# A gated recurrence: the state's low part by one scan instruction, (z-1)*h on VectorE, and ScalarE's large copies in halves

## The chip, the cores and the metric

The kernel runs on the 8 cores of one Trainium2 chip. Every core computes its own 8th of the batch and none speaks to another. The metric is the device time in microseconds (us) of the slowest core. Four engines do the work: TensorE (PE in the profile; its weight loads are PEld), VectorE (DVE), ScalarE (ACT) and, at the start only, GpSimd (POOL). SyncE issues the DMA transfers.

## What is computed

A gated recurrent unit over T = 64 steps for a batch of 128 sequences with 256 features, conditioned on a second input, with the input added to the output:

```
vz, vr, vh = cond @ C_z + b_z, cond @ C_r + b_r, cond @ C + b
for t in 0..63:
    z  = sigmoid(x[t] @ W_z + h @ U_z + vz)
    r  = sigmoid(x[t] @ W_r + h @ U_r + vr)
    hh = tanh   (x[t] @ W   + (r * h) @ U + vh)
    h  = (1 - z) * h + z * hh
    out[t] = x[t] + h
```

All of it is float32, 256 features in and out. Step t+1 needs h of step t, so the 64 steps are a chain.

## The kernel before

**Layout.** Each core has B = 16 sequences. Features lie on the 128 partitions in NC = 2 halves, so a value of one step is a tile of 128 x 32 (2 halves x 16 sequences). The steps are cut into chunks of 16; the gate sums of a chunk lie in one PSUM bank for each of the gates R, Z, H (`pre`), two chunks in turn. What does not depend on h (x @ W, with v copied in first) is added into these banks for the next chunk by matmuls of 256 columns (line 354, `project`), which are spread as fillers over the steps of the current chunk.

**Precision.** A float32 operand of the recurrent product is a sum of a high and a low f16 part. U is `u_hi + u_lo`, the state (times 2^12) is `h_hi + h_lo`, and r*h is `rh_hi + rh_lo`. Each gate gets hi*hi, lo*hi and hi*lo, four matmuls of 128x128 weights each. `frames` holds `rh_hi`, `h_hi` and `h_lo` with zeros beside them, so that most matmuls can be 48 columns wide (line 324); the ones that need the newest value are 16 columns wide (line 316).

**Guessing.** The high part need not be exact: the low part is the exact value less the high part. So the kernel makes `r_guess` and `hh_guess` from sums that lack the low parts (lines 332, 558, 533), takes `h_hi` and `rh_hi` from them early, and sends only the low parts through the late path. `guess_sums` are copies of four steps' sums (line 488).

**One step, in the order in which each engine has it.** The order is written out by hand in one block for each engine, and engines wait for each other by semaphores.

- VectorE (nearly all of it by the helper `combine`, line 629): `rh` = r*h; `rh_lo` = rh - rh_hi; `s` = keep*h, where keep = 1-z; `q_guess` = z*hh_guess; `h_hi` = s + q_guess (written to `frames`); `hi_less_s` = h_hi - s; `q` = z*hh; `h_lo` = q - hi_less_s (to `frames`); the new h (`h_all`) = s + q; `rh_hi` = r_guess*h_hi. At some steps a piece of `x_lo` (line 687) or the output of four steps (line 642) follows.
- ScalarE: r (line 524, to PSUM), keep (528), z (529), hh_guess (533), hh (544, a tanh, to PSUM), r_guess (558). Between hh and r_guess of steps 0, 1, 3 and 13 of a chunk stands a large copy of 512 elements a partition: v into a bank of the next chunk (`seed`, line 474) or x into `x_hi` (line 466).
- TensorE: the H sums from rh_hi (guess, hi, lo), one filler, the four of `rh_lo`, the other fillers, then from h_hi the R guess, R hi, R lo and Z hi, then R with `h_lo`, then Z lo and Z with `h_lo`.

Of the kernel before, what the change touches and what calls it, by code (L numbers as in the profile page):

```python
# [23 lines left out]
ALU = mybir.AluOpType  # L24
# [9 lines left out]
NC = 2  # L34
# [11 lines left out]
F32_BIAS, F32_ONE, F32_EXPONENT, F32_SIGN = 127, 1 << 23, 255 << 23, -(1 << 31)  # L46
# [5 lines left out]
HI_HI, LO_HI, HI_LO = range(3)  # L52

# [10 lines left out]
def gated_recurrence(nc, x, small, u_all, w_all, c_all, out):  # L64
# [4 lines left out]
    with ExitStack() as ctx:  # L69
# [27 lines left out]
        OF_U, OF_SUM, BACK, MINUS_BACK = range(4)  # L97
        scales = sb("scales", [P, 4, 3], I32)
# [17 lines left out]
        s, q, q_guess = sb("s", [P, NC, B]), sb("q", [P, NC, B]), sb("q_guess", [P, NC, B])  # L116
        hi_less_s = sb("hi_less_s", [P, NC, B])
        x_plus_s = sb("x_plus_s", [P, NC, B])

        FRAMED = ("rh_hi", "h_hi", "h_lo")  # L120
        frames = sb("frames", [P, len(FRAMED), NC, FRAME], F16)
        framed = {name: frames[:, i] for i, name in enumerate(FRAMED)}
        rh_hi, h_hi, h_lo = (framed[name][:, :, EDGE:EDGE + B] for name in FRAMED)
# [7 lines left out]
        hh = hh_ps[:, 0:NC * B].rearrange("p (m b) -> p m b", m=NC)  # L131
# [146 lines left out]
        def _(sp):  # L278
# [20 lines left out]
        def _(pool):  # L299
            nc.gpsimd.memset(frames[:], 0.0).then_inc(frames_ready, 1)  # L300

# [4 lines left out]
            pool.wait_ge(scales_ready, 4)  # L306
# [4 lines left out]
        def _(pe):  # L311
# [15 lines left out]

            def times_u_guess(t, g, name):
# [133 lines left out]
        def _(act):  # L462
            def take_x_hi(c):

                act.wait_ge(x_loaded[c], 16)
                nc.scalar.copy(chunk_of(x_hi, c), chunk_of(x_sb, c)).then_inc(x_hi_ready, 1)  # L466

            def seed(c, g):
# [30 lines left out]
            act.wait_ge(scales_ready, 4)  # L499
# [11 lines left out]
            seed(0, R)  # L511
            back = []
# [232 lines left out]
```

## Time and profile before

| what | value |
|---|---|
| time of 3 runs | median 149.52 us (149.44 to 149.64) |
| the profiled execution: its time | 149.62 us |
| the profiled execution: span of the slowest core, core 3 | 147.8 us (cores: 145.5 to 147.8) |
| mean granted TensorE clock, core 3 | 0.965 |
| busy, share of the span | PE 93%, PEld 75%, DVE 76%, ACT 51%, POOL 2% |

The span runs from the first to the last instruction of a core; what is outside it is 1.8 us here. The rows are of core 3, the slowest. A timeline row gives the start of an instruction and its time, both in us; a matmul group "x4" stands at the start of its first. One step of the recurrence is read from one `rh` to the next.

### The profile page before, as it was taken

What the parts mean: (1) busy time and instruction counts of PE and PEld (TensorE: products, weight loads), DVE (VectorE), ACT (ScalarE), POOL (GpSimd) and SP (SyncE); (2) the same over time, 40 slices, a digit from 0 to 9 for tenths busy, and PEclk for the clock granted to TensorE, in tenths of its full rate; (3) what the DMA queues carried; (4) which work ended last, traced back from release to release, by engine and by line L of the source; (5) the groups of instructions that cost most, each with busy time, mean ns of one, the idle gap of its engine ahead of it and who ended that gap; (6) DMA issues with size and microseconds to landing.
All of it is one profiled execution on the core that took longest, in us unless ns stands there. A gap on an engine that the chain in (4) does not pass through costs nothing.

```text
span 147.8 us, 7218 instructions; the slowest of 8 cores (145.5 to 147.8 us)
## 1 busy us (share of the span) xinstructions
PE 137.5 (93%) x2967; PEld 111.5 (75%) x2967; DVE 112.6 (76%) x680; ACT 76.1 (51%) x430; POOL 3.5 (2%) x7
## 2 busy tenths in 40 slices
PE   7579999999999999999999999999999899998982
PEld 2268998878888878788888788888887667776661
DVE  0543738888787888888788888887887878787873
ACT  3034346655555576555546566554545454545451
POOL 1007000000000000000000000000000000000000
PEclk9965599999999999999999999999999999999999
DMA  4998000000000020000000100000000100000100
GB/s 120 220 279 297 11 0 4 9 4 0 4 4 0 7 75 0 4 7 0 7 4 0 71 9 0 7 4 7 0 4 4 73 4 4 0 4 0 62 4 18
DMA packets 2913, 4.94 MB, mean 33 GB/s; under 512 B 704, under 2 KB 832, under 8 KB 2880
## 3 DMA queue, kind: packets, MB, share of 16 engines
q1 hardware_dynamic: 2880, 4.48, 9.8%
q8 instruction: 23, 0.38, 1.1%
q14 instruction: 10, 0.08, 0.2%
HBM read 3.43 MB, written 1.05 MB: 30 GB/s over the span
## 4 chain that ended last, share of the span: by engine, by line
PE 80%; DVE 7%; DMA 4%; ACT 3%; issue 2%; SPq 1%; DVEq 0%
PE pre L324 25%; PE pre L354 18%; PE pre L316 17%; PE r_ps L332 9%; PE hh_ps L332 5%; DMA c_raw<-c 4%; PE pre L365 3%; DVE rh L629 2%; DVE rh_lo L629 2%; PE hh_ps L373 2%; ACT r_ps L524 2%; DVE frames L629 1%; PE r_ps L373 1%; SPq L280 1%; ACT x_hi L466 0%
## 5 line engine op out<-in xcount | busy, mean ns | idle before, releaser
L324 PE MATMUL pre<-frames,u_hi 128*128 128x48 f16 x1008 | 60.3, 183 | 0.0
L324 PE MATMUL pre<-frames,u_lo 128*128 128x48 f16 x756 | 48.7, 183 | 0.0
L324 PEld LDWEIGHTS pre<-frames,u_hi 128*128 128x128 f16 x1008 | 43.2, 96 | 0.0
L324 PEld LDWEIGHTS pre<-frames,u_lo 128*128 128x128 f16 x756 | 32.4, 96 | 0.0
L544 ACT ACTIVATE hh_ps<-pre 128x32 f32<-128x32 f32 x64 | 11.7, 182 | 23.1 <-PE pre L316 21.2
L558 ACT ACTIVATE r_guess<-r_ps 128x32 f32<-128x32 f32 x62 | 12.2, 198 | 15.2 <-PE r_ps L332 15.2
L524 ACT ACTIVATE r_ps<-pre 128x32 f32<-128x32 f32 x63 | 11.5, 182 | 15.8 <-PE pre L316 14.4
L316 PE MATMUL pre<-rh_lo,u_hi 128*128 128x16 f16 x252 | 16.3, 173 | 3.1 <-DVE rh_lo L629 2.8
L316 PEld LDWEIGHTS pre<-rh_lo,u_hi 128*128 128x128 f16 x252 | 10.4, 96 | 10.9 <-DVE rh_lo L629 8.8
L332 PEld LDWEIGHTS r_ps<-frames,u_hi 128*128 128x128 f16 x248 | 10.5, 96 | 10.5 <-DVE frames L629 4.1
L629 DVE SCALAR_TENSOR_TENSOR rh<-r_ps,h_all 128x32 f32<-128x32 f32 x63 | 12.0, 191 | 7.5 <-ACT r_ps L524 6.5
L332 PE MATMUL r_ps<-frames,u_hi 128*128 128x48 f16 x248 | 16.6, 185 | 1.1 <-DVE frames L629 0.5
L332 PE MATMUL hh_ps<-frames,u_hi 128*128 128x48 f16 x248 | 16.9, 186 | 0.2 <-DVE frames L629 0.2
L316 PE MATMUL pre<-frames,u_hi 128*128 128x16 f16 x252 | 16.2, 173 | 0.0
L629 DVE SCALAR_TENSOR_TENSOR frames<-r_guess,frames 128x32 f16<-128x32 f32 x62 | 11.9, 192 | 4.2 <-ACT r_guess L558 1.2
L354 PE MATMUL pre<-x_lo,w_hi 128*128 128x256 f32 x48 | 14.8, 353 | 0.0
L354 PE MATMUL pre<-x_hi,w_lo 128*128 128x256 f32 x48 | 14.0, 347 | 0.0
L354 PE MATMUL pre<-x_hi,w_hi 128*128 128x256 f32 x48 | 13.8, 355 | 0.0
L629 DVE SCALAR_TENSOR_TENSOR rh_lo<-rh,frames 128x32 f16<-128x32 f32 x63 | 12.1, 192 | 2.2
L629 DVE SCALAR_TENSOR_TENSOR frames<-q,hi_less_s 128x32 f16<-128x32 f32 x62 | 11.9, 192 | 2.1
L629 DVE SCALAR_TENSOR_TENSOR frames<-s,q_guess 128x32 f16<-128x32 f32 x62 | 11.9, 192 | 2.1
L528 ACT ACTIVATE keep<-pre 128x32 f32<-128x32 f32 x63 | 12.4, 197 | 2.2
(60 smaller groups left out, 201.3 us busy)
## 6 DMA issues: line engine op xcount, KB each, us to landing
x_sb<-x_t SPq DMA_DIRECT2D x4, 256.0 KB, 8.5
u_raw<-u SPq DMA_DIRECT2D x3, 256.0 KB, 3.7
c_raw<-c SPq DMA_DIRECT2D x3, 256.0 KB, 6.2
w_raw<-w SPq DMA_DIRECT2D x3, 256.0 KB, 7.7
out<-y_sb SPq DMA_DIRECT2D x3, 256.0 KB, 2.1
out<-y_sb SPq DMA_DIRECT2D x1, 192.0 KB, 2.1
out<-y_sb SPq DMA_DIRECT2D x1, 48.0 KB, 1.5
small_sb<-small SPq DMA_DIRECT2D x1, 19.0 KB, 5.6
```

Of the source, the lines that this page charges most:

```text
L280: sp.dma_start(u_raw[:, g], u_all[g]).then_inc(u_loaded[g], 16)
L316: mm = nc.tensor.matmul(sums(t, g)[:, m], weights[:, g, k, m * P:(m + 1) * P], moving[:, k], start=False, stop=last and k == NC - 1, skip_ ...
L324: mm = nc.tensor.matmul(out_wide, weights[:, g, k, m * P:(m + 1) * P], framed[name][:, k, part], start=False, stop=False, skip_group_check ...
L332: mm = nc.tensor.matmul(out_wide, u_hi[:, g, k, m * P:(m + 1) * P], framed[name][:, k, part], start=False, stop=False, skip_group_check=True)
L354: mm = nc.tensor.matmul(chunk_sums(c, g, m), weights[:, g, k, m * P:(m + 1) * P], chunk_of(moving, c)[:, :, k], start=False, stop=False, s ...
L365: return nc.tensor.matmul(bank[:], zero.to_broadcast([P, P]), zero.to_broadcast([P, 512]), start=True, stop=True)
L373: mm = nc.tensor.matmul(v_ps[g][:, m], c_raw[:, g, k, m * P:(m + 1) * P], cond_t[:, k], start=(g != H and m + k == 0), stop=(k == NC - 1), ...
L524: nc.scalar.activation(r, sums(t, R), ACT.Sigmoid, scale=back_r).then_inc(r_ready, 1)
L528: nc.scalar.activation(keep[:], sums(t, Z), ACT.Sigmoid, scale=minus_back_z).then_inc(gates_ready, 1)
L544: nc.scalar.activation(hh, sums(t, H), ACT.Tanh, scale=back_h).then_inc(hh_ready, 1)
L558: nc.scalar.activation(r_guess[:].rearrange("p m b -> p (m b)"), guess_sums(t + 1, R), ACT.Sigmoid, scale=back_r).then_inc(r_guess_ready, 1)
L629: return nc.vector.scalar_tensor_tensor(out=place, in0=a, scalar=scale, in1=b, op0=ALU.mult, op1=op)
```

## The change

1. **The low part by a scan.** `hh` is no longer written to PSUM but to every second element of a new tile `terms` in SBUF (128 x 2 x 16 x 2); beside each hh lies `s_less_hi` = s - h_hi. A tile `factors` of the same form holds 0 and z*2^12 in turn. `tensor_tensor_scan` computes state = factor*state + term from element to element over the 64 interleaved elements; so each first element gives hh, and each second one z*2^12*hh + (s - h_hi), which is `h_lo`. The result goes as f16 to a new tile `row`, from which TensorE reads every second element (`h_lo_row`). `q` and the new h are still made, after it. z*2^12 (`z_state`) is one more VectorE instruction in a step.
2. **(z-1)*h on VectorE.** ScalarE's keep is dropped; VectorE makes `minus_s` = (z-1)*h between `rh` and `rh_lo`, and signs are turned where s was used.
3. **VectorE's order.** `rh_hi` goes ahead of the new h, and no longer waits for it. `rh` waits for the old h as well as for r. The output of one step is made in each step (`finish`, between h_hi and s_less_hi) in place of four steps' at once, and x_lo in eight pieces of 64 elements in place of four of 128.
4. **ScalarE's copies.** From chunk 2 on, `seed` and `take_x_hi` copy 256 elements at a time, at steps 15, 0, 1, 3, 4, 5 and 12, 13 of a chunk, and stand after r_guess. The three seeds of chunk 1 stand ahead of step 0, and x_hi of chunk 1 right after z of step 0.
5. **TensorE's order.** Z lo goes ahead of the wait for `h_lo`, two fillers instead of one stand ahead of `rh_lo`, and the fillers come in another order.

The core of the diff (the semaphore counts follow the new number of instructions):

```diff
-        keep = sb("keep", [P, NC, B])
+        factors = sb("factors", [P, NC, B, 2])
+        terms = sb("terms", [P, NC, B, 2])
+        z_state, hh, s_less_hi = factors[:, :, :, 1], terms[:, :, :, 0], terms[:, :, :, 1]
...
+        row = sb("row", [P, EDGE + NC * B + EDGE, 2], F16)
+        scanned = row[:, EDGE:EDGE + NC * B]
+        h_lo_row = row[:, :, 1]
...
-        hh = hh_ps[:, 0:NC * B].rearrange("p (m b) -> p m b", m=NC)
...
-                project(todo, products[:1])
+                project(todo, products[:2])
                 pe.wait_ge(rh_lo_ready, t)
                 times_u(t, H, u_hi, rh_lo, last=True).then_inc(hh_summed, 1)
-                project(todo, products[1:])
+                project(todo, products[2:])
...
                 times_u_framed(t + 1, Z, u_hi, "h_hi")
+                times_u_framed(t + 1, Z, u_lo, "h_hi")
                 pe.wait_ge(h_lo_ready, t + 1)
                 times_u(t + 1, R, u_hi, h_lo, last=True).then_inc(r_summed, 1)
-                times_u_framed(t + 1, Z, u_lo, "h_hi")
-                times_u_framed(t + 1, Z, u_hi, "h_lo").then_inc(z_summed, 1)
+                times_u_h_lo(t + 1, Z).then_inc(z_summed, 1)
...
-                if t:
-                    nc.scalar.activation(keep[:], sums(t, Z), ACT.Sigmoid, scale=minus_back_z).then_inc(gates_ready, 1)
...
-            def rh_low(t):
+            def rh_low_and_minus_s(t):
+                h_old = h_all[:, t - 1]
+                dve.wait_ge(h_made, h_count(t - 1))
                 dve.wait_ge(r_ready, t)
-                combine(rh[:], r, h_all[:, t - 1], ALU.mult).then_inc(rh_made, 1)
+                combine(rh[:], h_old, r, ALU.mult).then_inc(rh_made, 1)
+                dve.wait_ge(gates_ready, z_count(t))
+                nc.vector.scalar_tensor_tensor(out=minus_s[:], in0=z[:], scalar=1.0, in1=h_old, op0=ALU.subtract,
+                                               op1=ALU.mult).then_inc(s_made, 1)
                 dve.wait_ge(rh_made, rh_count(t))
                 combine(rh_lo[:], rh[:], rh_hi[:], ALU.subtract).then_inc(rh_lo_ready, 1)
...
-                dve.wait_ge(gates_ready, keep_count(t))
-                combine(s[:], keep[:], h_old, ALU.mult).then_inc(s_made, 1)
                 dve.wait_ge(gates_ready, hh_guess_count(t))
                 z_times(q_guess[:], hh_guess[:]).then_inc(s_made, 1)
+                nc.vector.tensor_single_scalar(z_state, z[:], STATE, ALU.mult).then_inc(h_made, 1)
                 dve.wait_ge(s_made, q_guess_count(t))
-                combine(h_hi[:], s[:], q_guess[:], ALU.add).then_inc(h_made, 1)
+                combine(h_hi[:], q_guess[:], minus_s[:], ALU.subtract).then_inc(h_made, 1)
+                finish(t - 1)
                 dve.wait_ge(h_made, h_hi_count(t))
-                combine(hi_less_s[:], h_hi[:], s[:], ALU.subtract).then_inc(h_made, 1)
-
+                combine(s_less_hi, minus_s[:], h_hi[:], ALU.subtract, scale=-1.0).then_inc(h_made, 1)
+
+                dve.wait_ge(h_made, s_less_hi_count(t))
                 dve.wait_ge(hh_ready, t + 1)
-                z_times(q[:], hh).then_inc(h_made, 1)
-                dve.wait_ge(h_made, q_count(t))
-                combine(h_lo[:], q[:], hi_less_s[:], ALU.subtract).then_inc(h_lo_ready, 1)
-                combine(h_new, s[:], q[:], ALU.add).then_inc(h_made, 1)
-
-                dve.wait_ge(h_made, h_count(t))
+                nc.vector.tensor_tensor_scan(scanned.rearrange("p kb two -> p (kb two)"),
+                                             factors[:].rearrange("p k b two -> p (k b two)"),
+                                             terms[:].rearrange("p k b two -> p (k b two)"),
+                                             0.0, ALU.mult, ALU.add).then_inc(h_lo_ready, 1)
+                combine(q[:], z_state, hh, ALU.mult).then_inc(h_made, 1)
                 dve.wait_ge(r_guess_ready, t)
                 combine(rh_hi[:], r_guess[:], h_hi[:], ALU.mult).then_inc(rh_made, 1)
+                dve.wait_ge(h_made, q_count(t))
+                combine(h_new, q[:], minus_s[:], ALU.subtract).then_inc(h_made, 1)
```

**VectorE, one step.** The rows below are the built program's order of instructions; the words in brackets are the semaphores that are waited for ahead of an instruction. An instruction holds one wait itself. Where there are two, the first named is a waiting instruction of its own that stands ahead, and the last named is the one in the instruction. `row` is the scan's output; what is written to `terms` is s_less_hi, and to `factors` z*2^12. Before:

```order
L629 SCALAR_TENSOR_TENSOR rh<-r_ps,h_all 128x32 [waits r_ready]
L629 SCALAR_TENSOR_TENSOR rh_lo<-rh,frames 128x32 [waits rh_made]
L629 SCALAR_TENSOR_TENSOR s<-keep,h_all 128x32 [waits gates_ready]
L629 SCALAR_TENSOR_TENSOR q_guess<-z,hh_guess 128x32 [waits gates_ready]
L629 SCALAR_TENSOR_TENSOR frames<-s,q_guess 128x2x16 [waits s_made]
L629 SCALAR_TENSOR_TENSOR hi_less_s<-frames,s 128x32 [waits h_made]
L629 SCALAR_TENSOR_TENSOR q<-z,hh_ps 128x32 [waits hh_ready]
L629 SCALAR_TENSOR_TENSOR frames<-q,hi_less_s 128x2x16 [waits h_made]
L629 SCALAR_TENSOR_TENSOR h_all<-s,q 128x32
L629 SCALAR_TENSOR_TENSOR frames<-r_guess,frames 128x2x16 [waits r_guess_ready,h_made]
```

Now, the same step (the scan is the row of line 717):

```order
L663 SCALAR_TENSOR_TENSOR rh<-h_all,r_ps 128x32 [waits r_ready,h_made]
L671 SCALAR_TENSOR_TENSOR minus_s<-z,h_all 128x32 [waits gates_ready]
L663 SCALAR_TENSOR_TENSOR rh_lo<-rh,frames 128x32 [waits rh_made]
L663 SCALAR_TENSOR_TENSOR q_guess<-z,hh_guess 128x32 [waits gates_ready]
L708 TENSOR_SCALAR factors<-z 128x32
L663 SCALAR_TENSOR_TENSOR frames<-q_guess,minus_s 128x2x16 [waits s_made]
L681 SCALAR_TENSOR_TENSOR y_sb<-h_all,x_sb 128x32
L663 SCALAR_TENSOR_TENSOR terms<-minus_s,frames 128x32 [waits h_made]
L717 SCALAR_TENSOR_TENSOR row<-factors,terms 128x64 [waits hh_ready,h_made]
L663 SCALAR_TENSOR_TENSOR q<-factors,terms 128x32
L663 SCALAR_TENSOR_TENSOR frames<-r_guess,frames 128x2x16 [waits r_guess_ready]
L663 SCALAR_TENSOR_TENSOR h_all<-q,minus_s 128x32 [waits h_made]
```

The instruction that takes r and the one that takes hh each had one wait; each now has a separate waiting instruction for r or hh ahead of it. The two that made h_lo from hh are one, and rh_hi, which had two waits, has one.

**TensorE, from the R guess to the next H guess, at step 2.** Line 332 (before) and 362 (now) is the guess. Before:

```order
L332 MATMUL r_ps<-frames,u_hi 128x48 [waits h_made,guess_seeded0]
L332 MATMUL r_ps<-frames,u_hi 128x48 x3
L324 MATMUL pre<-frames,u_hi 128x48 x4
L324 MATMUL pre<-frames,u_lo 128x48 x4
L324 MATMUL pre<-frames,u_hi 128x48 x4
L316 MATMUL pre<-frames,u_hi 128x16 [waits h_lo_ready]
L316 MATMUL pre<-frames,u_hi 128x16 x3
L324 MATMUL pre<-frames,u_lo 128x48 x4
L324 MATMUL pre<-frames,u_hi 128x48 x4
```

Now:

```order
L362 MATMUL r_ps<-frames,u_hi 128x48 [waits h_made,guess_seeded0]
L362 MATMUL r_ps<-frames,u_hi 128x48 x3
L340 MATMUL pre<-frames,u_hi 128x48 x4
L340 MATMUL pre<-frames,u_lo 128x48 x4
L340 MATMUL pre<-frames,u_hi 128x48 x4
L340 MATMUL pre<-frames,u_lo 128x48 x4
L332 MATMUL pre<-row,u_hi 128x16 [waits h_lo_ready]
L332 MATMUL pre<-row,u_hi 128x16 x3
L352 MATMUL pre<-row,u_hi 128x48 x4
```

The four matmuls of Z lo moved from behind the wait for h_lo to ahead of it.

## Rows read from the trace of the kernel before

**Rows 1.** The page: busy us, share of the span and instructions, by engine.

```profile
PE 137.5 (93%) x2967; PEld 111.5 (75%) x2967; DVE 112.6 (76%) x680; ACT 76.1 (51%) x430; POOL 3.5 (2%) x7
```

**Rows 2.** Timeline, one step: start, time, engine, line, instruction, idle before it.

```profile
70.36 0.19 DVE L629 SCALAR_TENSOR_TENSOR frames<-s,q_guess 128x32 f16<-128x32 f32 x1
70.48 0.18 ACT L544 ACTIVATE hh_ps<-pre 128x32 f32<-128x32 f32 x1 [0.39 <-PE pre L316]
70.59 0.19 DVE L629 SCALAR_TENSOR_TENSOR hi_less_s<-frames,s 128x32 f32<-128x32 f16 x1
...
70.61 0.27 PE L332 MATMUL r_ps<-frames,u_hi 128*128 128x48 f16 x4
70.70 0.18 DVE L629 SCALAR_TENSOR_TENSOR q<-z,hh_ps 128x32 f32<-128x32 f32 x1
...
70.92 0.19 DVE L629 SCALAR_TENSOR_TENSOR frames<-q,hi_less_s 128x32 f16<-128x32 f32 x1
...
71.16 0.26 PE L316 MATMUL pre<-frames,u_hi 128*128 128x16 f16 x4
...
71.46 0.18 ACT L524 ACTIVATE r_ps<-pre 128x32 f32<-128x32 f32 x1 [0.34 <-PE pre L316]
...
71.67 0.19 DVE L629 SCALAR_TENSOR_TENSOR rh<-r_ps,h_all 128x32 f32<-128x32 f32 x1 [0.24 <-ACT r_ps L524]
...
71.90 0.19 DVE L629 SCALAR_TENSOR_TENSOR rh_lo<-rh,frames 128x32 f16<-128x32 f32 x1
...
72.15 0.26 PE L316 MATMUL pre<-rh_lo,u_hi 128*128 128x16 f16 x4
...
72.44 0.18 ACT L544 ACTIVATE hh_ps<-pre 128x32 f32<-128x32 f32 x1 [0.22 <-PE pre L316]
```

**Rows 3.** Timeline: VectorE takes hh from PSUM at step 0 and at step 63.

```profile
19.87 0.18 ACT L544 ACTIVATE hh_ps<-pre 128x32 f32<-128x32 f32 x1 [1.68 <-PE pre L354]
...
20.16 0.19 DVE L629 SCALAR_TENSOR_TENSOR frames<-z,hh_ps 128x32 f16<-128x32 f32 x1 [2.72 <-ACT hh_ps L544]
...
145.37 0.18 ACT L544 ACTIVATE hh_ps<-pre 128x32 f32<-128x32 f32 x1 [0.48 <-PE pre L316]
145.58 0.19 DVE L629 SCALAR_TENSOR_TENSOR q<-z,hh_ps 128x32 f32<-128x32 f32 x1 [0.24 <-ACT hh_ps L544]
```

**Rows 4.** Timeline: VectorE takes hh_guess (step 1) and r_guess (step 3) from SBUF.

```profile
22.49 0.20 ACT L533 ACTIVATE hh_guess<-hh_ps 128x32 f32<-128x32 f32 x1 [0.17 <-PE hh_ps L332]
...
22.72 0.19 DVE L629 SCALAR_TENSOR_TENSOR q_guess<-z,hh_guess 128x32 f32<-128x32 f32 x1 [0.17 <-ACT hh_guess L533]
...
27.59 0.20 ACT L558 ACTIVATE r_guess<-r_ps 128x32 f32<-128x32 f32 x1
...
27.90 0.19 DVE L629 SCALAR_TENSOR_TENSOR frames<-r_guess,frames 128x32 f16<-128x32 f32 x1 [0.17 <-ACT r_guess L558]
```

**Rows 5.** Timeline: h_hi and the R guess at step 10, where TensorE has two waits.

```profile
72.33 0.19 DVE L629 SCALAR_TENSOR_TENSOR frames<-s,q_guess 128x32 f16<-128x32 f32 x1
...
72.67 0.26 PE L332 MATMUL r_ps<-frames,u_hi 128*128 128x48 f16 x4
...
72.77 0.26 PE L324 MATMUL pre<-frames,u_hi 128*128 128x48 f16 x4
```

**Rows 6.** Groups by line and shape: count, busy us, mean ns, idle before.

```profile
L642 DVE SCALAR_TENSOR_TENSOR y_sb<-h_all,x_sb 128x128 f32<-128x128 f32 x15 | 4.3, 284 | 0.0
...
L604 DVE TENSOR_TENSOR v<-v_plain,scales 128x64 f32<-128x64 f32 x1 | 0.4, 430 | 0.0
```

**Rows 7.** Timeline of VectorE: `rh` of steps 1, 2, 48 and 63.

```profile
22.04 0.18 DVE L629 SCALAR_TENSOR_TENSOR rh<-r_ps,h_all 128x32 f32<-128x32 f32 x1
...
24.26 0.19 DVE L629 SCALAR_TENSOR_TENSOR rh<-r_ps,h_all 128x32 f32<-128x32 f32 x1
...
115.10 0.19 DVE L629 SCALAR_TENSOR_TENSOR rh<-r_ps,h_all 128x32 f32<-128x32 f32 x1
...
144.60 0.19 DVE L629 SCALAR_TENSOR_TENSOR rh<-r_ps,h_all 128x32 f32<-128x32 f32 x1
```

More of the change, by code:

```diff
@@ L112, in gated_recurrence @@
         z = sb("z", [P, NC, B])
-        keep = sb("keep", [P, NC, B])
+        factors = sb("factors", [P, NC, B, 2])
+        terms = sb("terms", [P, NC, B, 2])
+        z_state, hh, s_less_hi = factors[:, :, :, 1], terms[:, :, :, 0], terms[:, :, :, 1]
         r_guess, hh_guess = sb("r_guess", [P, NC, B]), sb("hh_guess", [P, NC, B])
         rh, rh_lo = sb("rh", [P, NC, B]), sb("rh_lo", [P, NC, B], F16)
-        s, q, q_guess = sb("s", [P, NC, B]), sb("q", [P, NC, B]), sb("q_guess", [P, NC, B])
-        hi_less_s = sb("hi_less_s", [P, NC, B])
+        minus_s = sb("minus_s", [P, NC, B])
+        q, q_guess = sb("q", [P, NC, B]), sb("q_guess", [P, NC, B])
         x_plus_s = sb("x_plus_s", [P, NC, B])
-        FRAMED = ("rh_hi", "h_hi", "h_lo")
+        FRAMED = ("rh_hi", "h_hi")
         frames = sb("frames", [P, len(FRAMED), NC, FRAME], F16)
         framed = {name: frames[:, i] for i, name in enumerate(FRAMED)}
-        rh_hi, h_hi, h_lo = (framed[name][:, :, EDGE:EDGE + B] for name in FRAMED)
+        rh_hi, h_hi = (framed[name][:, :, EDGE:EDGE + B] for name in FRAMED)
+        row = sb("row", [P, EDGE + NC * B + EDGE, 2], F16)
+        scanned = row[:, EDGE:EDGE + NC * B]
+        h_lo_row = row[:, :, 1]
+        h_lo = h_lo_row[:, EDGE:EDGE + NC * B].rearrange("p (k b) -> p k b", k=NC)
         pre = [[pb(f"pre{parity}{g}", [P, CHUNK, NC, B]) for g in range(3)] for parity in range(2)]
@@ L326, in times_u_framed, with times_u_h_lo @@
                 return mm
+            def times_u_h_lo(t, g):
+                bank = pre[t // CHUNK % 2][g][:].rearrange("p t m b -> p (t m b)")
+                for k in range(NC):
+                    for m in range(NC):
+                        at = (t % CHUNK * NC + m) * B
+                        before = EDGE if k == 0 and at >= EDGE else 0
+                        behind = EDGE if k == NC - 1 and at + B + EDGE <= 512 else 0
+                        start = EDGE + k * B
+                        mm = nc.tensor.matmul(bank[:, at - before:at + B + behind],
+                                              u_hi[:, g, k, m * P:(m + 1) * P],
+                                              h_lo_row[:, start - before:start + B + behind],
+                                              start=False, stop=False, skip_group_check=True)
+                return mm
             def times_u_guess(t, g, name):
@@ L511, in _ @@
             seed(0, R)
+            act.wait_ge(guess_marked, 1)
+            for g in (H, R, Z):
+                seed(1, g)
             back = []
-            for what, g in ((BACK, R), (BACK, Z), (MINUS_BACK, Z), (BACK, H)):
+            for what, g in ((BACK, R), (BACK, Z), (BACK, H)):
                 register = act.alloc_register()
@@ L516, in _ @@
                 back.append(register)
-            back_r, back_z, minus_back_z, back_h = back
+            back_r, back_z, back_h = back
             for t in range(T):
@@ L560, in _ @@
                 if t % GROUP == GROUP - 2 and t + GROUP < T:
-                    act.wait_ge(h_made, q_count(t))
                     seed_guess(t // GROUP + 1, H)
+                if at in X_HI_STEPS and c + 2 < CHUNKS:
+                    take_x_hi(c + 2, X_HI_STEPS[at] * HALF, HALF)
+                if at in SEED_STEPS and 0 < c < CHUNKS - 1:
+                    g, half = SEED_STEPS[at]
+                    seed(c + 1, g, half * HALF, HALF)
+                if at == CHUNK - 1 and c + 2 < CHUNKS:
+                    g, half = SEED_STEPS[-1]
+                    seed(c + 2, g, half * HALF, HALF)
         @block.vector
@@ L698, in _ @@
             t = T - 1
-            rh_low(t)
-            dve.wait_ge(gates_ready, z_count(t))
-            combine(s[:], keep[:], h_all[:, t - 1], ALU.mult).then_inc(s_made, 1)
+            rh_low_and_minus_s(t)
+            finish(t - 1)
             dve.wait_ge(s_made, q_guess_count(t - 1) + 1)
-            result(x_plus_s[:], s[:], x_sb[:, t]).then_inc(x_plus_s_ready, 1)
+            result(x_plus_s[:], minus_s[:], x_sb[:, t], -1.0 / STATE).then_inc(x_plus_s_ready, 1)
             dve.wait_ge(hh_ready, T)
```

106 lines of the change are left out of this document (53 added, 53 removed).

## The prediction

> **What bounds the kernel now.** I read the page by engine first: PE is busy for 93% of the span [rows 1]. A matmul's record here lasts longer than the distance to the next group (a group of four takes 0.26 us, and the next starts 0.10 behind it [rows 5]), so this share does not say that TensorE is full. The next view is the timeline of one step, with the question of what each instruction on the way from one hh to the next started after. Rows 2 give a closed loop, in which each piece starts 0.2 to 0.3 us after the one before it: hh at 70.48, q 0.22 later, h_lo 0.22, the R matmuls with h_lo 0.24, r 0.30, rh 0.21, rh_lo 0.23, the H matmuls with rh_lo 0.25, the next hh 0.29. The sum is 1.96 us, which is the whole step. So a step is a chain of eight latencies through three engines, and no engine is the bound. VectorE stands close by: q starts 0.11 behind hi_less_s too [rows 2], so hh and VectorE's own queue reach q together. The last view is rh over the whole run [rows 7]: from step 48 to 63, where no large copies are left, 29.50 us are 15 steps of 1.967. From step 2 to 48, 90.84 us are 46 steps, 0.37 more than 46 times 1.967. Step 1 alone takes 2.22. The recurrence is 62 such steps; the rest of the span is loading, the first chunk's products and the last store.
>
> **Part 1: the scan.** It removes one link: q to h_lo to matmul is 0.22 + 0.24 = 0.46 us [rows 2]. In its place stand the scan's duration and what lies between the end of h_lo and the matmul, 0.24 - 0.19 = 0.05 [rows 2]. The scan's duration is in no row. It writes 64 elements a partition. An ordinary instruction takes 0.19 us for 32 [rows 2] and 0.284 for 128 [rows 6], so about 0.001 us an element and 0.223 for 64. That is the lower bound. The upper one is the longest 64-element instruction in the rows, 0.430 [rows 6]. I take 0.284, that of 128 elements: each element of a scan needs a multiplication and then an addition on the result of the element before it, two dependent operations where the ordinary instruction has none, so I count each element twice. So 0.284 + 0.05 = 0.33 replaces 0.46: minus 0.13 a step. With the lower bound it is minus 0.19, with the upper one plus 0.02.
>
> The Trainium skill, "DVE: opcode table, instruction layouts, handler registers and perf-mode slots", section Datapath and trigger behaviour, says that the built-in scan runs at half throughput, since the result is carried back to an earlier stage. By that rule the value is the 0.284 taken, and by full throughput the sum below would be 3.8 us lower; no row here shows a scan.
>
> **Part 1 again: the wait for hh.** The order of instructions shows what the diff hides: q had one wait, the scan has two, and the one for hh is a waiting instruction of its own ahead of it. It is the one that comes last. What such a wait costs is in the rows. VectorE took hh from PSUM 0.21 after its start with one wait at step 63, and 0.29 after it with two at step 0 [rows 3]. From SBUF it took hh_guess after 0.23 with one wait, and r_guess after 0.31 with a separate one [rows 4]. TensorE took h_hi after 0.25 with one [rows 2], and after 0.34 with two at step 10 [rows 5]. Three pairs, 0.08 to 0.09 each. The same r_guess instruction pays nothing where h is the later of its two, since that wait is in the instruction itself; so what counts is which one is late. For the scan hh to start becomes 0.31 (SBUF, two waits) where 0.22 was: plus 0.09 a step.
>
> **Part 2 and the wait for r.** rh gets a wait for the old h, and with it r, which comes last, moves to a separate instruction: 0.29 for 0.21, plus 0.08 a step. minus_s fits behind rh: rh_lo waits for rh anyway (0.23), the distance between free instructions is 0.11 (hi_less_s to q [rows 2]), and z now comes first of ScalarE's two, since keep is gone. Dropping keep gains nothing by itself, as nothing in the loop of rows 2 waits for z. If z came late, rh_lo behind it would be late by as much.
>
> **Parts 3 and 5.** VectorE's own queue from rh to the scan is rh_lo 0.23, q_guess 0.11, h_hi 0.22, s_less_hi 0.22, scan 0.22, in all 1.00; z_state and the output of one step lie in the gaps of 0.22. By hh the scan is reached after 0.23 + 0.25 + 0.29 + 0.31 = 1.08. So VectorE has 0.08 to spare and the added instructions cost nothing; without that cover each would be 0.11. TensorE has Z lo before the wait for h_lo now: from h_hi 0.25 to the R guess, then five groups of 0.10, 0.77 in all, against 0.52 (h_hi to the scan) + 0.33 = 0.85 for h_lo. Hidden, and at the steps where the R guess is 0.09 later about even. The two fillers ahead of rh_lo: the H guess, two more groups and two fillers take some 0.5, and rh_lo arrives later than that, as r, rh and rh_lo (0.30 + 0.29 + 0.23 + 0.25 behind the h_lo matmul) lie between. Cost nothing. The smaller pieces of x_lo and of the output hide behind the wait for r.
>
> **Part 4: the copies.** They cost at most the 0.37 us of steps 2 to 47. Halves, and behind r_guess, fit between r_guess and the next r. I take minus 0.37. Step 1 stays at 2.22: it waits for the first chunk's products on TensorE, as does the start. The extra POOL memsets and three seeds lie in waits for loads and matmuls. SyncE's stores come no later than the last output does: nothing.
>
> **The sum.** A step changes by 0.09 + 0.08 - 0.13 = plus 0.04, more closely 0.165 to 0.17 less 0.125, 0.044. Times 62 it is 2.7 us. 149.62 (the profiled execution's own time) + 2.7 - 0.37 = 151.95. The median of the runs is 0.1 lower, so 151.9. A step becomes 2.01.
>
> **Rivals.**
> - *A separate wait costs nothing in these two places.* The scan then starts after VectorE's own 1.00 and hh's 0.23 + 0.25 + 0.29 + 0.23 = 1.00. A step changes by 0.01 - 0.125 = minus 0.115, 7.1 us in all. Z lo now shows where the R guess has two waits, 17 steps: 0.34 + 0.52 = 0.86 from h_hi against 0.44 + 0.33 = 0.77, so 0.08 each, 1.3 in all. 149.5 - 7.1 + 1.3 - 0.4 = 143.3, faster. It decides from a price of 0.06 a wait downward, where two of them equal the link that is gone. Against it stand three pairs of rows; for it, that each pair has an instruction of another kind or place. The Trainium skill, "VectorE: DVE Perf Modes", section The DRAIN you can't avoid, has copies with a semaphore after each take no longer than copies with one at the end. By that rule this rival would hold; the rows speak of another case, a separate wait that is late, and have 0.08. Chance 0.12.
> - *Only one of the two pays.* 149.5 + 62 x (0.044 - 0.085) - 0.4 = 146.6. Chance 0.04.
> - *The scan runs at full rate*, 0.223: 3.8 us less than the forecast, 148.1. Nothing in the rows excludes it. Chance 0.08.
> - *The scan is slower than I take it*, midway to the upper bound, 0.36: 62 x 0.076 = 4.7 more, 156.6. Chance 0.14. Its output is strided f16, which no row has.
>
> **How the numbers follow.** The forecast, 150.8 to 153, has 0.62. The range, 148.0 to 156.5, takes in the full-rate scan and a scan up to 0.35, and leaves out the first two rivals and the far half of the last. A measurement of this kernel tells about 0.2% from no change. Faster by more than that: 0.12 + 0.04 + 0.07 = 0.23; slower: 0.61 + 0.13 = 0.74; the same 0.03, between the full-rate scan and the forecast.
>
> **What the profile would show.** rh starts 0.29 after r and the scan 0.31 after hh (0.21 and 0.23 in the first rival). The scan has a mean of 284 ns. The matmul with h_lo starts 0.33 to 0.34 after the scan starts. A step is 2.01 us, and behind step 1 all are alike within 0.02. VectorE idles ahead of the scan, and TensorE ahead of the matmuls with h_lo. If VectorE has no idle time there, my cover for z_state and the output is gone, and if TensorE has none, Z lo is the cost.

## The result, and the profile after

| | before | changed |
|---|---|---|
| median of 4 runs | 149.51 us (149.44 to 149.64) | 152.47 us (151.63 to 152.88) |
| ratio to before, 95% interval | | 1.0189 (1.0145 to 1.0234) |
| the profiled execution | 149.62 us | 152.32 us |
| first rh to last rh, slowest core | 22.04 to 144.60, 122.56 us | 22.33 to 147.24, 124.91 us |

The changed kernel is slower by 1.9%. For the experiments further down, the medians are over all executions, the ratios over those in the faster of the chip's two states, each against the kernel before in its own session (149.59 to 150.13 us).

The page by engine, to be read against [rows 1]:

```profile
PE 132.9 (88%) x2967; PEld 109.5 (73%) x2967; DVE 111.9 (74%) x800; ACT 70.9 (47%) x375; POOL 3.7 (2%) x9
```

TensorE, VectorE and ScalarE are busy for a smaller share than before, VectorE too, although it has 120 instructions more. What grew is idle time. These are groups of the page; behind the second bar stands the idle time just before their instructions, and then what ended it:

```profile
L578 ACT ACTIVATE terms<-pre 128x32 f32<-128x32 f32 x64 | 12.9, 201 | 35.9 <-PE pre L332 34.3
L332 PEld LDWEIGHTS pre<-rh_lo,u_hi 128*128 128x128 f16 x252 | 10.4, 96 | 19.4 <-DVE rh_lo L663 19.4
L663 DVE SCALAR_TENSOR_TENSOR rh<-h_all,r_ps 128x32 f32<-128x32 f32 x63 | 11.8, 187 | 16.3 <-ACT r_ps L558 15.9
...
L717 DVE TENSOR_TENSOR_SCAN row<-factors,terms 128x64 f16<-128x64 f32 x62 | 18.1, 291 | 6.4 <-ACT terms L578 0.5
```

VectorE idles 16.3 us ahead of `rh` and 6.4 ahead of the scan; the scan takes 291 ns. One step of the changed kernel, the timeline that answers to [rows 2]:

```profile
69.97 0.29 DVE L717 TENSOR_TENSOR_SCAN row<-factors,terms 128x64 f16<-128x64 f32 x1
...
70.32 0.26 PE L332 MATMUL pre<-row,u_hi 128*128 128x16 f16 x4
...
70.61 0.18 ACT L558 ACTIVATE r_ps<-pre 128x32 f32<-128x32 f32 x1 [0.40 <-PE pre L332]
...
70.90 0.19 DVE L663 SCALAR_TENSOR_TENSOR rh<-h_all,r_ps 128x32 f32<-128x32 f32 x1 [0.19 <-ACT r_ps L558]
71.00 0.18 DVE L671 SCALAR_TENSOR_TENSOR minus_s<-z,h_all 128x32 f32<-128x32 f32 x1
71.12 0.19 DVE L663 SCALAR_TENSOR_TENSOR rh_lo<-rh,frames 128x32 f16<-128x32 f32 x1
...
71.37 0.26 PE L332 MATMUL pre<-rh_lo,u_hi 128*128 128x16 f16 x4
...
71.66 0.20 ACT L578 ACTIVATE terms<-pre 128x32 f32<-128x32 f32 x1 [0.64 <-PE pre L332]
71.67 0.19 DVE L663 SCALAR_TENSOR_TENSOR terms<-minus_s,frames 128x32 f32<-128x32 f32 x1
...
71.96 0.29 DVE L717 TENSOR_TENSOR_SCAN row<-factors,terms 128x64 f16<-128x64 f32 x1
```

From scan to scan: to the matmul with h_lo 0.35, to r 0.29, to rh 0.29, to rh_lo 0.22, to its matmul 0.25, to hh 0.29, to the scan 0.30; 1.99 us. Against [rows 2], r to rh is 0.08 longer (0.29 for 0.21), hh to VectorE 0.08 longer (0.30 for 0.22), and q to the matmul, 0.46, has become 0.35. The other links are 0.02 shorter together. A step is longer by 0.03.

TensorE hardly idles ahead of the matmuls with h_lo: 0.3 us in the whole run, and its weight loads 2.6. Still the steps where the R guess has two waits take 1.99 to 2.00 like the others, so Z lo ahead of the wait costs nothing here.

Four steps are much longer than that: step 11 takes 2.35 us, step 38 2.19, step 47 2.26 and step 56 2.05, within 0.02 on all eight cores. Step 11, where the scan starts late:

```profile
43.38 0.20 ACT L578 ACTIVATE terms<-pre 128x32 f32<-128x32 f32 x1 [0.57 <-PE pre L332]
43.39 0.19 DVE L663 SCALAR_TENSOR_TENSOR terms<-minus_s,frames 128x32 f32<-128x32 f32 x1
...
44.04 0.29 DVE L717 TENSOR_TENSOR_SCAN row<-factors,terms 128x64 f16<-128x64 f32 x1 [0.46 <-ACT terms L578]
```

Both operands are there by 43.58, and the scan starts at 44.04, 0.66 after hh where other steps have 0.30. Its releaser is named, but had been done for long.

So the 2.70 us between the two profiled executions are:

- the 61 steps behind step 1, 0.028 each, 1.71 (26 undisturbed steps, from rh 12 at 44.97 to rh 38 at 96.83, are 1.995 each, before 1.967);
- the four long steps, 0.35 + 0.19 + 0.27 + 0.06 = 0.87;
- step 1, 2.32 for 2.22, 0.10;
- the long steps of before, gone, minus 0.37;
- the start of the recurrence, 0.29 later, and the end, 0.06.

The sum is 2.66. The 0.29 is no effect of the change: the first rh stands between 19.8 and 22.0 us on the eight cores before, and between 19.4 and 22.3 now.

### The profile page after: what moved, and what is told of

It reads as the page before. It is cut to its first block, busy times and chain, and to the rows that moved or that the text cites. A ratio compares the mean times of both kernels' runs of the same rounds, so it can differ in the third digit from the quotient of the medians.

```text
span 150.5 us, 7343 instructions; the slowest of 8 cores (147.6 to 150.5 us)
## 1 busy us (share of the span) xinstructions
PE 132.9 (88%) x2967; PEld 109.5 (73%) x2967; DVE 111.9 (74%) x800; ACT 70.9 (47%) x375; POOL 3.7 (2%) x9
## 3 DMA queue, kind: packets, MB, share of 16 engines
HBM read 3.43 MB, written 1.05 MB: 30 GB/s over the span
## 4 chain that ended last, share of the span: by engine, by line
PE 57%; DVE 22%; ACT 7%; issue 6%; DMA 4%; SPq 1%; DVEq 1%
PE pre L340 18%; PE pre L332 14%; PE pre L384 9%; PE r_ps L362 8%; ACT r_ps L558 7%; DVE rh L663 6%; DVE rh_lo L663 4%; DMA c_raw<-c 4%; DVE minus_s L671 4%; PE pre L395 3%; DVE frames L663 3%; PE hh_ps L403 2%; DVE q_guess L663 2%; DVE factors L708 2%; PE hh_ps L362 1%
## 5 line engine op out<-in xcount | busy, mean ns | idle before, releaser
L340 PE MATMUL pre<-frames,u_hi 128*128 128x48 f16 x756 | 45.2, 183 | 0.0
L340 PEld LDWEIGHTS pre<-frames,u_hi 128*128 128x128 f16 x756 | 32.4, 96 | 0.0
L578 ACT ACTIVATE terms<-pre 128x32 f32<-128x32 f32 x64 | 12.9, 201 | 35.9 <-PE pre L332 34.3
L332 PEld LDWEIGHTS pre<-rh_lo,u_hi 128*128 128x128 f16 x252 | 10.4, 96 | 19.4 <-DVE rh_lo L663 19.4
L663 DVE SCALAR_TENSOR_TENSOR rh<-h_all,r_ps 128x32 f32<-128x32 f32 x63 | 11.8, 187 | 16.3 <-ACT r_ps L558 15.9
L332 PE MATMUL pre<-rh_lo,u_hi 128*128 128x16 f16 x252 | 16.3, 173 | 8.5 <-DVE rh_lo L663 7.1
L717 DVE TENSOR_TENSOR_SCAN row<-factors,terms 128x64 f16<-128x64 f32 x62 | 18.1, 291 | 6.4 <-ACT terms L578 0.5
L332 PE MATMUL pre<-row,u_hi 128*128 128x16 f16 x252 | 16.3, 173 | 0.3 <-DVE row L717 0.3
L352 PE MATMUL pre<-row,u_hi 128*128 128x48 f16 (+1 forms) x252 | 16.2, 182 | 0.0
L395 PE MATMUL pre<-const-float32-0.0 128*128 128x512 f16 x29 | 12.1, 505 | 0.8 <-PEq L775 0.8
L561 ACT ACTIVATE z<-pre 128x32 f32<-128x32 f32 x64 | 12.6, 197 | 0.4 <-PE pre L384 0.3
L567 ACT ACTIVATE hh_guess<-hh_ps 128x32 f32<-128x32 f32 x62 | 12.2, 197 | 0.3 <-PE hh_ps L362 0.3
```

The costliest lines, as they stand in the source:

```text
L332: mm = nc.tensor.matmul(sums(t, g)[:, m], weights[:, g, k, m * P:(m + 1) * P], moving[:, k], start=False, stop=last and k == NC - 1, skip_ ...
L340: mm = nc.tensor.matmul(out_wide, weights[:, g, k, m * P:(m + 1) * P], framed[name][:, k, part], start=False, stop=False, skip_group_check ...
L352: mm = nc.tensor.matmul(bank[:, at - before:at + B + behind], u_hi[:, g, k, m * P:(m + 1) * P], h_lo_row[:, start - before:start + B + beh ...
L395: return nc.tensor.matmul(bank[:], zero.to_broadcast([P, P]), zero.to_broadcast([P, 512]), start=True, stop=True)
L561: nc.scalar.activation(z[:], sums(t, Z), ACT.Sigmoid, scale=back_z).then_inc(gates_ready, 1)
L578: nc.scalar.activation(hh, sums(t, H), ACT.Tanh, scale=back_h).then_inc(hh_ready, 1)
```

## The experiments

### A separate wait in the kernel before

```diff
+                if t > 1:
+                    dve.wait_ge(h_made, h_count(t - 1))
                 dve.wait_ge(r_ready, t)
                 combine(rh[:], r, h_all[:, t - 1], ALU.mult).then_inc(rh_made, 1)
```

> The kernel before with one thing added: rh waits for the old h (long made) as well as for r, so that the wait for r becomes a waiting instruction of its own. No arithmetic changes. My theory (a separate wait that is late costs 0.08 us): r to rh grows from 0.21 to 0.29 us, the step from 1.97 to about 2.05, the time by 62 x 0.08 = 5.0 to about 154.5 us. Rival (the longer way from r to rh in the changed kernel comes from its operands or order, not from the wait): 149.5 us, r to rh stays 0.21.

Measured: 154.08 us, ratio 1.0285 (1.0262 to 1.0308). The timeline, `rh` and the two things that it waits for:

```profile
87.00 0.18 DVE L629 SCALAR_TENSOR_TENSOR h_all<-s,q 128x32 f32<-128x32 f32 x1
...
87.44 0.18 ACT L524 ACTIVATE r_ps<-pre 128x32 f32<-128x32 f32 x1 [0.17 <-PE pre L316]
...
87.72 0.19 DVE L629 SCALAR_TENSOR_TENSOR rh<-r_ps,h_all 128x32 f32<-128x32 f32 x1 [0.17 <-ACT r_ps L524]
```

r to rh is 0.28 where it was 0.21, and most steps are 2.03 or 2.04 us where they were 1.97. A wait for something that was ready 0.54 us earlier (h_all ends at 87.18) costs 4.5 us, most of it because the wait for r is pushed into an instruction of its own. The rival, the operands, is out: here they are those of before. Three steps are longer than the rest here too, step 3 (2.12), step 33 (2.40) and step 44 (2.13), by 0.56 us together.

### The waits of rh in the other order

```diff
+                dve.wait_ge(r_ready, t)
                 dve.wait_ge(h_made, h_count(t - 1))
-                dve.wait_ge(r_ready, t)
```

> The changed kernel with the two waits ahead of rh in the other order, so that the old h has the separate waiting instruction and r the wait inside rh. My theory: r to rh 0.21 in place of 0.29, step 1.92, time about 152.4 - 5.0 = 147.4 us, and a little less if the long steps (11, 38, 47) also come from the separate wait. Rival (operands or order): 152.4 us, no change.

Measured: 148.63 us, ratio 0.9922 (0.9891 to 0.9952); its steps are 1.94 us, but for step 1 and three others. The same two waits, in the other order, are worth 4.0 us (0.9922 against 1.0189 of before). This is less than the 5.0 expected, and the timeline says why:

```profile
119.39 0.18 ACT L558 ACTIVATE r_ps<-pre 128x32 f32<-128x32 f32 x1 [0.17 <-PE pre L332]
119.50 0.20 ACT L561 ACTIVATE z<-pre 128x32 f32<-128x32 f32 x1
119.60 0.19 DVE L663 SCALAR_TENSOR_TENSOR rh<-h_all,r_ps 128x32 f32<-128x32 f32 x1 [0.22 <-ACT r_ps L558]
...
119.73 0.19 DVE L671 SCALAR_TENSOR_TENSOR minus_s<-z,h_all 128x32 f32<-128x32 f32 x1
119.84 0.18 DVE L663 SCALAR_TENSOR_TENSOR rh_lo<-rh,frames 128x32 f16<-128x32 f32 x1
```

rh is 0.21 behind r again, but minus_s now waits for z (0.23 behind it) and holds rh_lo back to 0.24 behind rh. The 0.08 of the late rh had covered that. Of the long steps, step 11 stays (2.29), while 38, 47 and 56 fall to 1.97, 2.07 and 1.93.

### One wait for the scan as well

hh and s_less_hi count up one semaphore, so one wait stands for both; `scan_count(t)` is 2*t + 1. The waits of rh stay in the other order, as above.

```diff
-                combine(s_less_hi, minus_s[:], h_hi[:], ALU.subtract, scale=-1.0).then_inc(h_made, 1)
-                dve.wait_ge(h_made, s_less_hi_count(t))
-                dve.wait_ge(hh_ready, t + 1)
+                combine(s_less_hi, minus_s[:], h_hi[:], ALU.subtract, scale=-1.0).then_inc(hh_ready, 1)
+                dve.wait_ge(hh_ready, scan_count(t))
```

> The changed kernel with the swapped waits of rh and, for the scan, one semaphore that both hh and s_less_hi count up, so that the scan has a single wait. My theory: r to rh 0.21, hh to scan 0.23; then VectorE's own queue (1.00 from rh to scan) is next, and Z lo shows where the R guess has two waits: step 1.86 to 1.88, time 143 to 145 us. Rival (the waits cost nothing): 152.4 us. Rival on VectorE's queue (the added instructions take more than their gaps): step 1.93 or more, 148 us or more.

Measured: 143.82 us, ratio 0.9609 (0.9593 to 0.9625). The change as it stands costs 1.9%; the same work with its waits merged gains 3.9%. The timeline:

```profile
118.12 0.19 DVE L663 SCALAR_TENSOR_TENSOR rh<-h_all,r_ps 128x32 f32<-128x32 f32 x1 [0.23 <-ACT r_ps L558]
...
118.36 0.18 DVE L663 SCALAR_TENSOR_TENSOR rh_lo<-rh,frames 128x32 f16<-128x32 f32 x1
...
118.68 0.19 DVE L663 SCALAR_TENSOR_TENSOR frames<-q_guess,minus_s 128x32 f16<-128x32 f32 x1
...
118.89 0.20 ACT L578 ACTIVATE terms<-pre 128x32 f32<-128x32 f32 x1 [0.55 <-PE pre L332]
118.90 0.19 DVE L663 SCALAR_TENSOR_TENSOR terms<-minus_s,frames 128x32 f32<-128x32 f32 x1
...
119.13 0.29 DVE L716 TENSOR_TENSOR_SCAN row<-factors,terms 128x64 f16<-128x64 f32 x1
```

The scan starts 0.24 behind hh and 0.23 behind s_less_hi: both reach it at about the same time, and VectorE's own way from rh to the scan is 1.01. Steps are 1.87 to 1.88, and 1.89 to 1.90 where the R guess has two waits, but for steps 1 (2.24) and 3 (2.11); the first rival's arithmetic had 1.85 and 0.08 more.

### Both pairs in the other order

The swap of rh as above, and at the scan:

```diff
-                dve.wait_ge(h_made, s_less_hi_count(t))
                 dve.wait_ge(hh_ready, t + 1)
+                dve.wait_ge(h_made, s_less_hi_count(t))
```

> The changed kernel with both pairs of waits in the other order: the old h and s_less_hi have the separate waiting instructions, r and hh the waits inside rh and the scan. s_less_hi comes from VectorE's own queue and is about as late as hh. My theory (what is late in a separate waiting instruction pays 0.08, whoever made it): s_less_hi to the scan 0.30 in place of 0.22, rh to scan 1.09, the step 1.94 as in the run rh_swap, the time about 148 us. Rival (the price is only that of a result from another engine): rh to scan 1.01, step 1.87, about 143.8 us as in the run joined.

Measured: 148.31 us, ratio 0.9868 (0.9804 to 0.9932), step 1.94, as in the run with rh alone. The timeline:

```profile
100.50 0.19 DVE L663 SCALAR_TENSOR_TENSOR terms<-minus_s,frames 128x32 f32<-128x32 f32 x1
100.50 0.20 ACT L578 ACTIVATE terms<-pre 128x32 f32<-128x32 f32 x1 [0.58 <-PE pre L332]
...
100.80 0.29 DVE L717 TENSOR_TENSOR_SCAN row<-factors,terms 128x64 f16<-128x64 f32 x1
```

hh and s_less_hi start together, and the scan 0.30 behind both, where a single wait has 0.23. The price falls on VectorE's own result as well. Where the two things waited for come together, no order helps, only a single wait.

### The scan's link, and the scan's own time

The changed kernel without the scan:

```diff
-                dve.wait_ge(h_made, s_less_hi_count(t))
                 dve.wait_ge(hh_ready, t + 1)
-                nc.vector.tensor_tensor_scan(...).then_inc(h_lo_ready, 1)
                 combine(q[:], z_state, hh, ALU.mult).then_inc(h_made, 1)
+                dve.wait_ge(h_made, q_count(t))
+                combine(h_lo, q[:], s_less_hi, ALU.add).then_inc(h_lo_ready, 1)
```

> The changed kernel with the scan taken out again: q with a single wait for hh, then the low part from q and s_less_hi by an ordinary instruction into the same tile; rh keeps its separate wait. It gives the link its price: the scan's 0.30 + 0.35 from hh to the matmul become 0.23 + 0.22 + 0.25 = 0.70, so the step grows from 2.00 to about 2.05 and the time to about 155.5 us. Rival (the scan is the loss in this change): the step is shorter than 2.00 and the time below 152 us.

Measured: 155.50 us, ratio 1.0384 (1.0355 to 1.0413), steps 2.06. Even with the separate wait that it brings, the scan is worth 0.06 a step. It is not the loss in this change.

> The changed kernel with a row of probes at VectorE's start, on a tile of zeros: the scan over 32, 64, 128, 256 and 512 elements, then the ordinary multiply-and-add instruction over the same five sizes. Their output is read by nobody. If a scan takes two cycles an element: about 0.002 us an element, so 0.23, 0.29, 0.42, 0.69 and 1.2 us, against 0.19, 0.22, 0.29, 0.42 and 0.69 for the ordinary one. If it runs at the ordinary rate with a larger fixed part: 0.29 at 64 and then 0.001 an element, 0.36 at 128 and 0.76 at 512. The total time is not the question; the start is later by the probes where they are in the way.

The groups of the probes, mean ns behind the comma (L615 is the scan, L617 the ordinary instruction):

```profile
L615 DVE TENSOR_TENSOR_SCAN probe_out<-probe 128x512 f32<-128x512 f32 x1 | 1.2, 1201 | 0.0
L617 DVE SCALAR_TENSOR_TENSOR probe_out<-probe 128x512 f32<-128x512 f32 x1 | 0.7, 689 | 0.0
...
L615 DVE TENSOR_TENSOR_SCAN probe_out<-probe 128x128 f32<-128x128 f32 x1 | 0.4, 399 | 0.0
L617 DVE SCALAR_TENSOR_TENSOR probe_out<-probe 128x128 f32<-128x128 f32 x1 | 0.3, 287 | 0.0
L615 DVE TENSOR_TENSOR_SCAN probe_out<-probe 128x64 f32<-128x64 f32 x1 | 0.3, 266 | 0.0
```

Between 128 and 512 elements the scan takes (1201 - 399) / 384 = 2.09 ns an element and the ordinary instruction (689 - 287) / 384 = 1.05. Twice, as counted. With 64 elements the probe takes 266 ns and the scan in the kernel 291; the probe reads one tile of zeros for both operands and writes float32, the kernel's scan reads two tiles and writes f16, and what makes the 25 ns was not tried.

### TensorE's order

The run `joined` with Z lo back behind the matmuls of R with h_lo:

```diff
-                times_u_framed(t + 1, Z, u_lo, "h_hi")
                 pe.wait_ge(h_lo_ready, t + 1)
                 times_u(t + 1, R, u_hi, h_lo, last=True).then_inc(r_summed, 1)
+                times_u_framed(t + 1, Z, u_lo, "h_hi")
```

> The run joined with Z lo put back behind the matmuls of R with h_lo. Theory A: z is then made 0.10 us later, minus_s waits for it, and rh_lo stands behind minus_s on VectorE; the step grows from 1.87 to about 1.96 and the time from 143.8 to about 149 us. Theory B (z has slack, and Z lo ahead of the wait only delays h_lo): the steps where the R guess has two waits fall from 1.89 to 1.87 and the time to about 143.5 us.

Measured: 150.08 us, ratio 1.0013 (0.9979 to 1.0047), steps 1.97. The timeline:

```profile
78.60 0.18 ACT L558 ACTIVATE r_ps<-pre 128x32 f32<-128x32 f32 x1
...
78.81 0.19 DVE L663 SCALAR_TENSOR_TENSOR rh<-h_all,r_ps 128x32 f32<-128x32 f32 x1 [0.23 <-ACT r_ps L558]
78.81 0.20 ACT L561 ACTIVATE z<-pre 128x32 f32<-128x32 f32 x1
...
79.04 0.19 DVE L671 SCALAR_TENSOR_TENSOR minus_s<-z,h_all 128x32 f32<-128x32 f32 x1
79.15 0.18 DVE L663 SCALAR_TENSOR_TENSOR rh_lo<-rh,frames 128x32 f16<-128x32 f32 x1
```

z is 0.21 behind r, minus_s waits for it, and rh_lo, which needs nothing of either, is 0.34 behind rh. Theory A holds. (z-1)*h on VectorE is free only with Z lo ahead of the wait; without that move the whole gain of `joined` is gone.

The two waits of the R guess in the other order, in `joined`:

```diff
+                pe.wait_ge(h_made, h_hi_count(t))
                 if t == 1 or t % GROUP == GROUP - 2:
                     pe.wait_ge(guess_seeded[R], min(1 + (t + 2) // GROUP, T // GROUP))
-                pe.wait_ge(h_made, h_hi_count(t))
```

> The run joined with TensorE's two waits ahead of the R guess (every fourth step) in the other order, so that h_hi, which comes last, has the wait inside the matmul. My theory: h_hi to the R guess is 0.25 there too in place of 0.34, these 16 steps fall from 1.89 to 1.87, and the time by about 0.3 us to 143.5. Rival (the 0.34 comes from the copy of the guess sums itself): no change.

Measured: 143.60 us, ratio 0.9588 (0.9554 to 0.9622). The time is not to be told from that of `joined`, but the trace is. h_hi and the R guess of step 30, in `joined`:

```profile
77.35 0.19 DVE L663 SCALAR_TENSOR_TENSOR frames<-q_guess,minus_s 128x32 f16<-128x32 f32 x1
...
77.69 0.26 PE L362 MATMUL r_ps<-frames,u_hi 128*128 128x48 f16 x4 [0.15 <-DVE frames L663]
```

and here:

```profile
77.99 0.19 DVE L663 SCALAR_TENSOR_TENSOR frames<-q_guess,minus_s 128x32 f16<-128x32 f32 x1
...
78.24 0.27 PE L362 MATMUL r_ps<-frames,u_hi 128*128 128x48 f16 x4
```

From h_hi to the R guess it was 0.34 and is 0.25. The steps of 1.89 and 1.90 are gone, all are 1.86 to 1.88 behind step 3. TensorE pays for a late separate wait too. With 4.1% under the kernel before, this version and `joined` (3.9%) are the fastest found.

### The copies alone

The kernel before with ScalarE's part 4, the order of the fillers, and nothing of VectorE's:

```diff
-                if at == X_HI_STEP and c + 2 < CHUNKS:
-                    take_x_hi(c + 2)
-                if at in SEED_STEPS and c + 1 < CHUNKS:
-                    seed(c + 1, SEED_STEPS[at])
...
+                if at in X_HI_STEPS and c + 2 < CHUNKS:
+                    take_x_hi(c + 2, X_HI_STEPS[at] * HALF, HALF)
+                if at in SEED_STEPS and 0 < c < CHUNKS - 1:
+                    g, half = SEED_STEPS[at]
+                    seed(c + 1, g, half * HALF, HALF)
...
```

> The kernel before with part 4 alone: halves of 256 elements behind r_guess at steps 15, 0, 1, 3, 4, 5, 12, 13, the seeds of chunk 1 ahead of step 0, and the order of the fillers that this needs. keep, q, h_lo and all waits of VectorE stay. My theory: the 0.37 us of long steps go, 149.5 becomes about 149.1 us. Rival (the copies were never late): no change.

Measured: 149.47 us, ratio 0.9982 (0.9951 to 1.0013): by the time alone not to be told from no change. In the trace all steps behind the first are 1.96 or 1.97, and the way from the first rh to the last is 121.97 us, 0.59 less than before [rows 7].

### Where the long steps come from

Counted in the built programs, with waiting instructions, and from zero, the late instruction of the changed kernel's four long steps is number 188 (the scan), 572 (rh_lo), 700 (minus_s) and 828 (q_guess) of VectorE's list: steps of 384, 128 and 128. In the kernel before with the added wait, the late ones are 60 (q_guess of step 3), 444 (rh of step 34) and 572, and in `joined` minus_s of step 3 is number 60.

Five memsets, small writes that nothing reads, at the start of VectorE's list move every later instruction five places on:

```diff
+            for i in range(5):
+                nc.vector.memset(pad[:, i], 0.0)
             nc.vector.memset(least[:], ...)
```

> The changed kernel with five more small memsets at VectorE's start, into a tile that nothing reads. The long steps of the changed kernel have their late instruction at places 188, 572, 700 and 828 of VectorE's list, all 128 or a multiple of it apart. If the place in the list decides, the lateness moves: in step 11 it starts 5 instructions earlier, at z_state in place of the scan, and the one of step 47 (now minus_s) goes to step 46 behind the scan. If the step decides (copies, stores, loads), it stays at the scan of step 11 and at minus_s of step 47. Time otherwise as the changed kernel, about 152.4 us.

Measured: 152.74 us, one run. Step 11 is 2.00 and steps 38, 46 and 47 are 1.99 or 2.00. The long ones are now step 2 (2.41), step 20 (2.08) and step 28 (2.35). Step 28 ends with rh of step 29, which is number 444 now:

```profile
78.89 0.19 DVE L666 SCALAR_TENSOR_TENSOR h_all<-q,minus_s 128x32 f32<-128x32 f32 x1
79.76 0.19 DVE L666 SCALAR_TENSOR_TENSOR rh<-h_all,r_ps 128x32 f32<-128x32 f32 x1 [0.68 <-ACT r_ps L559]
```

```profile
79.12 0.18 ACT L559 ACTIVATE r_ps<-pre 128x32 f32<-128x32 f32 x1
```

rh starts 0.64 behind r in place of 0.29. The lateness went with the place in the list, not with the step or its work. The other two hold numbers 60 (the scan, 0.71 behind hh) and 316 (q_guess). The old places are late as well, where it was expected: number 188 is z_state of step 11, and number 700 is q, behind the scan of step 46:

```profile
43.72 0.18 DVE L666 SCALAR_TENSOR_TENSOR q_guess<-z,hh_guess 128x32 f32<-128x32 f32 x1
...
43.88 0.18 DVE L711 TENSOR_SCALAR factors<-z 128x32 f32<-128x32 f32 x1
...
114.75 0.29 DVE L720 TENSOR_TENSOR_SCAN row<-factors,terms 128x64 f16<-128x64 f32 x1
...
115.13 0.19 DVE L666 SCALAR_TENSOR_TENSOR q<-factors,terms 128x32 f32<-128x32 f32 x1
```

z_state starts 0.16 behind q_guess where other steps have 0.10, and q 0.38 behind the scan where they have 0.21. Neither lies on the loop, and steps 11 and 46 are no longer than others. The run with the probes, the changed kernel with 11 instructions more at the start, agrees: steps 11, 38, 47 and 56 are ordinary, step 2 takes 2.14, and its late instruction, q_guess, is number 60.

So what is shown is that lateness comes at places 128 apart, and that it costs time where such a place falls on the loop. It does not come at all of them: in the changed kernel number 444 is on time, 60 and 316 are waiting instructions with nothing late behind them, and in `joined` 188, 444, 572, 700 and 828 are on time. A version with more late separate waits has more of it (four, and 0.87 us, in the changed kernel; one, of 0.24 us, in `joined`), but the run without the scan has only one (step 3, 2.39 us), although it keeps the late wait for r. The cause stays open. A hint is in the DMA's traffic: the page counts ten transfers of 8 KB in a queue of the kind `instruction`, and in the changed kernel the DMA engines move 8 KB at 62.2, 80.0, 97.9 and 134.3 us, just behind numbers 316, 444, 572 and 828 (about 61.9, 79.4, 97.3 and 133.7). That VectorE waits there for its next instructions would fit, but number 444 is followed by a transfer too and is not late, and no run tested it.

## Why the prediction was right or wrong

- **What bounds the kernel: right.** The loop of rows 2 is what each run moved. Every change of a link came out in the step, also where VectorE was less busy than before.
- **The wait for hh: right.** Expected 0.31 from hh to the scan, measured 0.30. The runs with one wait (0.24) and with the other one separate (0.30, from s_less_hi) show that it is the wait. So *only one of the two pays* is out: each separate wait that comes last costs 0.06 to 0.08 by itself.
- **The wait for r: right.** Expected 0.29, measured 0.29, and 0.28 in the kernel before with nothing changed but the wait.
- **The scan: right in kind, its link 0.02 too short.** Expected 284 ns and 0.33 us to the matmul, measured 291 and 0.35. The link saved 0.11 and not 0.125. The scan takes twice the time for an element, as taken.
- **The sum of a step: 0.044 expected, 0.028 measured.** The shorter saving would make it 0.06; hh to the scan and the links beside it were each about 0.01 shorter than in the rows of before. 62 x 0.016 is 1.0 us less than the 2.7 of the sum.
- **"Behind step 1 all are alike within 0.02": wrong.** This is the step that failed. The sum took every step as the same; four have 0.87 us more between them, by the place of an instruction in VectorE's list. "Step 1 stays at 2.22" is wrong too, it takes 2.32.
- **That 151.9 comes within 0.4% of 152.47 is in part luck.** The sum had 1.0 us too much in its steps, and nothing for the long steps (0.87), step 1 (0.10) and the later start and end on the slowest core (0.35). Together that is 0.3 us too little.
- **VectorE's queue and minus_s: right, with less to spare than thought.** The added instructions cost nothing here. With rh early, minus_s costs 0.02 by its wait for z, and with z 0.10 later, 0.10. TensorE's idle time ahead of the h_lo matmuls, named as a sign, is nearly missing (0.3 us), yet Z lo is not a cost.
- **The copies: minus 0.37 expected.** The trace of the part alone has minus 0.59 between the first and the last rh, of which its time shows nothing that can be told from zero.
- **The first rival** described, with its arithmetic, what the waits had hidden: 143.3 us for a kernel whose waits cost nothing, 143.82 measured for one that does not have them. Its mechanism is out, since the waits do cost. Its term for Z lo, 0.08 at 17 steps, was 0.02. **The slow and the full-rate scan** are out by the probes.

The Trainium skill, "DVE: opcode table, instruction layouts, handler registers and perf-mode slots", section Datapath and trigger behaviour, has the scan at half throughput: the probes agree, 2.09 against 1.05 ns an element. The Trainium skill, "VectorE: DVE Perf Modes", section The DRAIN you can't avoid, has a semaphore on each copy cost nothing; its own case was not run, and where a late wait stands in an instruction of its own, the runs have 0.06 to 0.09 us each time.

## What to carry to other kernels

In a chain of short instructions, look in the built program at where each wait stands, not only at whether it is there: of two waits ahead of one instruction, the one that comes last should be in the instruction itself, and where both come together they should share one semaphore. Here that was 8.6 us of 152, and made a loss of 1.9% into a gain of 3.9%. When work is moved onto an engine "behind" another instruction, ask what it waits for: an in-order queue passes that wait on to everything behind it.

## What the runs showed that was not expected

A wait for a result that had been there for 0.54 us made the kernel before 3% slower (154.08 against 149.59 us), by moving another wait. And VectorE starts an instruction up to 0.41 us late at some places of its list, all of them a multiple of 128 apart (numbers 60, 188, 316, 444, 572, 700 and 828), with the same long steps on all eight cores of the changed kernel; five memsets at the start, far away, moved the long steps from 11, 38, 47 and 56 to 2, 20 and 28.
